# Second attention: candidates taken off each row on GpSimd, one transpose per tile on TensorE, a Newton step as the first move

### Which function is being tuned?

```python
scores = jnp.einsum('bhqd,bhkd->bhqk', q, k) / jnp.float32(np.sqrt(dh))
attn = jax.nn.softmax(scores, axis=-1)
sr = MIN_SPARSITY + (1.0 - MIN_SPARSITY) * jax.nn.sigmoid(entropy_ema - entropy_threshold)
k_keep = jnp.maximum(1, (L * (1.0 - sr)).astype(jnp.int32))
order = jnp.argsort(-attn, axis=-1)
rank = jnp.argsort(order, axis=-1)
keep = rank < k_keep[None, :, None, None]
w = jnp.where(keep, attn, jnp.float32(0.0))
w = w / (jnp.sum(w, axis=-1, keepdims=True) + 1e-10)
out = jnp.einsum('bhqk,bhkd->bhqd', w, v)
```

### What does the change do?

- GpSimd subtracts the remaining candidates from the rows in place (`keep_only`, 16 operations of 128 x 512 per sample), and TensorE turns a tile with one transpose in place of two products. A candidate tile is free once GpSimd has subtracted it, not once TensorE has turned it.
- The first move of the threshold is a damped Newton step, three small VectorE operations, with the gain and base made on GpSimd; the bounds for the later moves are made on GpSimd too (`first_ends`, nine small operations).
- VectorE counts 4 rows and ScalarE 28. All counts are compared in the units that they come in, so the operation that converted the Sign sums is gone.
- `l1_take_values`, `weighed` and `doubt` use fewer operations. A few constants are made once, in the stage before.
- The orders of all five engines are new; the new GpSimd order and the heads of the VectorE and ScalarE orders are shown, the rest is cut.

```diff
--- before.py
+++ after.py
-ROWS_DVE = 6
+ROWS_DVE = 4
...
+DAMPED = 0.85
...
-KEEP_STEPS = 22
+KEEP_STEPS = 32
...
             def start_ends(b, ph="l1_attn"):
 
-                at, step = b % 2, guesses[b % 3][:, 1, :]
+                step = guesses[b % 3][:, 1, :]
                 pool.wait_ge(start_ready.sem, start_ready(ph, b, 1))
-                first = tried[at][:, 0, :]
+                first = tried_first[b % 2][:, 0, :]
                 link(nc.gpsimd.tensor_tensor(start_step[:], first, step, ALU.mult))
-                link(nc.gpsimd.tensor_tensor(under[at][:, 0, :], first, start_step[:], ALU.subtract))
-                link(nc.gpsimd.tensor_tensor(over[at][:, 0, :], first, start_step[:], ALU.add))
-                link(nc.gpsimd.tensor_scalar(under[at][:, 1, :], aim[:], PSEUDO, None, ALU.add))
-                nc.gpsimd.tensor_scalar(over[at][:, 1, :], aim[:], -PSEUDO, None, ALU.add).then_inc(ends_ready.sem, 1)
+                link(nc.gpsimd.tensor_tensor(first_gain, start_step[:], per_count, ALU.mult))
+                link(nc.gpsimd.tensor_tensor(first_base, first_gain, aim_below, ALU.mult))
+                nc.gpsimd.tensor_tensor(first_base, first_base, first, ALU.add).then_inc(ends_ready.sem, 1)
                 pool.wait_ge(ends_ready.sem, ends_ready(ph, b, 1))
+
+            def first_ends(b, ph="l1_attn"):
+
+                at = b % 2
+                pool.wait_ge(mid_ready.sem, mid_ready(ph, b, 1))
+                first, below = tried_first[at][:, 0, :], tried_first[at][:, 1, :]
+                link(nc.gpsimd.tensor_tensor(over[at][:, 0, :], first_side, start_step[:], ALU.mult))
+                link(nc.gpsimd.tensor_tensor(over[at][:, 0, :], over[at][:, 0, :], first, ALU.add))
+                link(nc.gpsimd.tensor_tensor(under[at][:, 0, :], over[at][:, 0, :], start_step[:], ALU.subtract))
+                link(nc.gpsimd.tensor_tensor(under[at][:, 1, :], below, under_below, ALU.subtract))
+                link(nc.gpsimd.tensor_tensor(under[at][:, 1, :], under[at][:, 1, :], first_side, ALU.mult))
+                link(nc.gpsimd.tensor_tensor(under[at][:, 1, :], under[at][:, 1, :], under_below, ALU.add))
+                link(nc.gpsimd.tensor_tensor(over[at][:, 1, :], over_below, below, ALU.subtract))
+                link(nc.gpsimd.tensor_tensor(over[at][:, 1, :], over[at][:, 1, :], first_side, ALU.mult))
+                nc.gpsimd.tensor_tensor(over[at][:, 1, :], over[at][:, 1, :], below, ALU.add).then_inc(ends_ready.sem, 1)
+                pool.wait_ge(ends_ready.sem, ends_ready(ph, b, 2))
 
             def candidates(b, g, ph="l1_attn"):
 
                 if g < CANDS:
                     pool.wait_ge(kept_ready.sem, kept_ready(ph, b, g // 2 + 1))
+                else:
+                    pool.wait_ge(over_ready.sem, over_ready(ph, b, 1))
                 if b or g >= CANDS:
                     used = b * GROUPS + g - CANDS
-                    pool.wait_ge(probsT_psum.sem, probsT_psum(ph, used // GROUPS, 2 * (used % GROUPS) + 2))
+                    pool.wait_ge(rows_ready.sem, rows_ready(ph, used // GROUPS, used % GROUPS + 1))
                 for two in (slice(0, 2), slice(2, 4)):
                     at_most_g = at_most[:, 4 * g + two.start:4 * g + two.stop, :]
                     last = nc.gpsimd.tensor_tensor(cands[g % CANDS][:, two, :], group_of(b, g)[:, two, :], at_most_g, ALU.mult)
                 last.then_inc(cand_ready.sem, 1)
+
+            def keep_only(b, g, ph="l1_attn"):
+
+                pool.wait_ge(marked_ready.sem, marked_ready(ph, b, g + 1))
+                for two in (slice(0, 2), slice(2, 4)):
+                    kept = group_of(b, g)[:, two, :]
+                    last = nc.gpsimd.tensor_tensor(kept, kept, cands[g % CANDS][:, two, :], ALU.subtract)
+                last.then_inc(rows_ready.sem, 1)
...
                         front_root(n + 3)
-                    if now(n):
-                        for g in range(2, CANDS):
-                            candidates(n, g)
                     if now(n + 1):
                         start_ends(n + 1)
                     if now(n):
-                        pool.wait_ge(over_ready.sem, over_ready(ph, n, 1))
-                        if now(n + 1):
-                            pool.wait_ge(mid_ready.sem, mid_ready(ph, n + 1, 1))
-                        for g in range(CANDS, CANDS + 2):
-                            candidates(n, g)
+                        candidates(n, 2)
+                        candidates(n, 3)
+                    if now(n + 1):
+                        first_ends(n + 1)
+                    if now(n):
+                        keep_only(n, 0)
+                        keep_only(n, 1)
+                        candidates(n, 4)
+                        keep_only(n, 2)
+                        candidates(n, 5)
+                        keep_only(n, 3)
+                        candidates(n, 6)
+                        keep_only(n, 4)
+                        candidates(n, 7)
+                    if now(n + 2):
+                        guess(n + 2)
+                    if now(n):
+                        keep_only(n, 5)
+                        keep_only(n, 6)
+                    if now(n + 2):
+                        ask_start(n + 2)
+                    if now(n):
+                        keep_only(n, 7)
                     if now(n - 1):
                         add_out(n - 1)
                     if now(n + 3):
                         split_l1(n + 3)
-                    if now(n):
-                        for g in range(CANDS + 2, GROUPS):
-                            candidates(n, g)
-                    if now(n + 2):
-                        pool.wait_ge(mid_ready.sem, mid_ready(ph, n + 1, 2))
-                        guess(n + 2)
+                    if n == B - 1:
+                        wide_root("l1_ffn", 0)
...
             def l1_turn_probs(b, h, ph="l1_attn"):
                 g = h // 2
-                pe.wait_ge(marked_ready.sem, marked_ready(ph, b, g + 1))
+                pe.wait_ge(rows_ready.sem, rows_ready(ph, b, g + 1))
                 if b * H + h == 0:
                     pe.wait_ge(mod_taken, MODS[ph] + 2)
                 if b * H + h >= 2:
@@ -1719,8 +1766,7 @@
                     for k in range(T):
                         at = slice(t * S + k * P, t * S + (k + 1) * P)
                         keys = slice(k * P, (k + 1) * P)
-                        mm(pb[6 + h % 2][:, at], row_of(b, 2 * h + t)[:, keys], C("ident"), start=True, stop=False)
-                        last = mm(pb[6 + h % 2][:, at], cands[g % CANDS][:, 2 * (h % 2) + t, keys], neg_ident, start=False, stop=True)
+                        last = nc.tensor.transpose(pb[6 + h % 2][:, at], row_of(b, 2 * h + t)[:, keys], C("ident"))
...
             def l1_take_values(b, ph="l1_attn"):
-                for t in range(T):
-                    last = V_.tensor_tensor(values_of(b, t).rearrange("p (h d) -> p h d", h=H)[:, :, 0:HD],
-                                            guess_bank(b)[:, t * D:(t + 1) * D].rearrange("p (h d) -> p h d", h=H),
-                                            W(ph, "bv").rearrange("p (h d) -> p h d", h=H), ALU.add)
-                last.then_inc(qkv_ready.sem, 1)
+                V_.tensor_tensor(V[:, :, ones_at(b)].rearrange("p t (h d) -> p t h d", h=H)[:, :, :, 0:HD],
+                                 guess_bank(b)[:, 0:T * D].rearrange("p (t h d) -> p t h d", t=T, h=H),
+                                 W(ph, "bv").rearrange("p (h d) -> p h d", h=H).unsqueeze(1).to_broadcast([P, T, H, HD]), ALU.add).then_inc(qkv_ready.sem, 1)
...
-            def count_above(b, it, ph="l1_attn"):
-
-                at = b % 2
+            def count_below(b, it, ph="l1_attn"):
+
+                at = (tried if it else tried_first)[b % 2]
                 if it == 0:
                     dve.wait_ge(start_ready.sem, start_ready(ph, b, 1))
                     dve.wait_ge(probs_ready.sem, probs_ready(ph, b, (ROWS_DVE + 1) // 2))
@@ -3019,20 +3073,28 @@
                 for j in range(ROWS_DVE):
                     if j >= len(flags):
                         dve.wait_ge(link_dve, linked[0] + 1 - len(flags))
-                    link(V_.tensor_scalar(flags[j % len(flags)], row_of(b, j), tried[at][:, 0, j:j + 1], 0.0, ALU.is_gt, ALU.add,
-                                          accum_out=tried[at][:, 1, j:j + 1]))
+                    link(V_.tensor_scalar(flags[j % len(flags)], row_of(b, j), at[:, 0, j:j + 1], 0.0, ALU.is_le, ALU.add,
+                                          accum_out=at[:, 1, j:j + 1]))
+
+            def first_move(b, ph="l1_attn"):
+
+                dve.wait_ge(counts_act.sem, counts_act(ph, b, 1))
+                dve.wait_ge(ends_ready.sem, ends_ready(ph, b, 1))
+                linkup()
+                link(V_.tensor_tensor(first_side, tried_first[b % 2][:, 1, :], keep_below, ALU.is_lt))
```

(181 more changed lines are left out.)

227 lines of the change are left out of this document (79 added, 148 removed).

### Where does the old version spend its time?

How to read it: one execution, slowest core, us unless ns; L and a number is a source line. 1 busy time by engine, 2 the same in 40 slices (tenths; PEclk the granted TensorE clock), 3 DMA queues, 4 the chain that set the end, 5 groups by cost and what they waited for, 6 DMA issues and landing times.

```text
span 2124.1 us, 41004 instructions
## 1 busy us (share of the span) xinstructions
PE 1647.6 (78%) x13637; PEld 1253.1 (59%) x13638; DVE 1527.8 (72%) x4823; ACT 1111.5 (52%) x3308; POOL 918.6 (43%) x1256
## 2 busy tenths in 40 slices
PE   4878898986288888787779967636777799999946
PEld 3445676764177777777779656513443477677733
DVE  6787765546698898998885842366756678888476
ACT  2544444437887888788742523203443366666600
POOL 4434322032334444343333467677410367767520
PEclk7988999986587798898789979957987899999957
DMA  4111111003000000000000123322110000000000
GB/s 140 47 48 39 30 31 30 16 6 119 16 9 9 16 9 9 17 10 8 1 2 17 61 63 103 108 60 75 49 67 20 14 1 2 1 2 1 2 1 20
DMA packets 67315, 67.73 MB, mean 32 GB/s; under 512 B 9955, under 2 KB 58966, under 8 KB 66566
## 3 DMA queue, kind: packets, MB, share of 16 engines
q1 hardware_dynamic: 58930, 53.09, 7.7%
q0 software_dynamic: 5120, 10.50, 1.9%
q10 hardware_dynamic: 3040, 1.38, 0.2%
HBM read 30.41 MB, written 8.39 MB: 18 GB/s over the span
## 4 chain that ended last, share of the span: by engine, by line
PE 32%; DVE 26%; POOL 12%; ACT 10%; issue 10%; SPq 7%; ACTq 1%; DMA 1%; DVEq 0%; POOLq 0%
SPq L674 6%; POOL weights L1139 4%; DVE weights L3082 3%; PE bank L1529 3%; PE bank L1545 3%; ACT rope_s L4164 3%; ACT rope_c L4164 3%; PE bank L1722 2%; PE bank L2068 2%; PE bank L1723 2%; POOL weights L1147 2%; PE bank L1736 2%; DVE small L3128 2%; DVE nmax L3009 2%; PE bank L2199 1%
## 5 line engine op out<-in xcount | busy, mean ns | idle before, releaser
L2669 DVE TENSOR_REDUCE nmax<-bank 128x4 f32<-128x1024 f32 x144 | 175.9, 1221 | 58.6 <-PE bank L1309 50.9
L1736 PE MATMUL bank<-V,probsT 128*128 128x9 f32 x1024 | 131.9, 259 | 19.9 <-ACT probsT L4175 19.2
L4375 ACT ACTIVATE big<-bank,nmax 128x256 f32<-128x256 f32 x256 | 119.7, 486 | 51.9 <-DVE nmax L3685 51.8
L1736 PEld LDWEIGHTS bank<-V,probsT 128*128 128x128 f32 x1024 | 130.7, 201 | 25.9 <-ACT probsT L4175 22.8
L876 POOL TENSOR_TENSOR big<-big,rinv 128x512 f32<-128x512 f32 x128 | 132.7, 1051 | 19.1 <-DVE rinv L3691 19.1
L1722 PE MATMUL bank<-const,big 128*128 128x128 f32 x512 | 119.6, 321 | 12.0 <-DVE hid L3141 8.2
L4175 ACT ACTIVATE probsT<-bank 128x512 f32<-128x512 f32 x128 | 75.6, 597 | 96.5 <-PE bank L1723 68.3
L3992 ACT ACTIVATE feat_o<-bank 128x1024 f32<-128x1024 f32 x72 | 73.7, 1024 | 94.8 <-PE bank L1309 66.9
L3992 ACT ACTIVATE O<-bank 128x1024 f32<-128x1024 f32 x72 | 73.7, 1024 | 91.3 <-PE bank L1309 62.6
L1723 PE MATMUL bank<-silu_b,hid 128*128 128x128 f32 x512 | 114.6, 311 | 0.0
L1723 PE MATMUL bank<-silu_b,feat_o 128*128 128x128 f32 x512 | 110.9, 302 | 0.0
(11 more groups left out here) (766 smaller groups left out, 5297.2 us busy)
## 6 DMA issues: line engine op xcount, KB each, us to landing
qT<-parts SPq DMA_DIRECT2D x276, 32.0 KB
big<-V SPq DMA_DIRECT2D x192, 32.0 KB
y_rows<-weights SPq DMA_DIRECT2D x24, 256.0 KB, 2.5
big<-parts SPq DMA_DIRECT2D x180, 32.0 KB
weights<-in_weights_l_ffn SPq DMA_DIRECT2D x1, 4832.0 KB, 14.5
weights<-in_weights_l_attn SPq DMA_DIRECT2D x1, 3904.0 KB, 12.9
qT<-V SPq DMA_DIRECT2D x96, 32.0 KB
weights<-in_weights_l_ffn SPq DMA_DIRECT2D x1, 2860.0 KB, 12.6
```

The lines of the kernel that those rows point to most:

```text
L1736: last = mm(pb[1][:, t * S + h * wide:t * S + (h + 1) * wide], probsT[:, h % 2, at:at + P], values_of(b, k)[:, h * wide:(h + 1) * wide], s ...
L2669: V_.tensor_reduce(to, scored.rearrange("p (i a n) -> p i a n", i=HPG, n=n), AX.X, ALU.max, negate=True).then_inc(score_max.sem, 1)
L4375: last = nc.scalar.activation(probs3[h % PROBS3][:, t * S:(t + 1) * S], pb[h % 4][:, t * S:(t + 1) * S], ACT.Exp, bias=nmax[:, h % H, t:t ...
```

### How long did it take before?

| | before |
|---|---|
| median of 3 runs | 2124.88 us (2119.49 to 2127.95) |
| profiled execution, its own time | 2125.89 us |
| its span | 2124.1 us |
| mean granted TensorE clock | 0.852 |
| PE busy | 1647.6 us (78%) |
| DVE busy | 1527.8 us (72%) |
| ACT busy | 1111.5 us (52%) |
| POOL busy | 918.6 us (43%) |
| MAX8 of this stage, first and last start | 579.4 and 1138.3 us |

### What was expected?

ScalarE, at 66 us a step, was taken as the fuller engine; with about 6 us of waits a step takes 72 us, 5 us less. Eight steps give 40 us, the last sample 5: 2125 - 45 = 2080 us, range 2050 to 2114.

### Did it help?

New time over old: 1.0163, so slower.

The changed kernel takes 2157.43 us (median of 8 runs, 2153.2 to 2163.67) against 2123.66 us (8 runs of the kernel before beside it): ratio 1.0163, interval 1.0146 to 1.0181. It is slower by 34 us, where 2080 us was forecast.

A forecast was written before the change was run, and what follows sets the result against it.

The forecast's parts named there:

- GpSimd's added 18.6 us per step: Second attention, each step: GpSimd gets 16 operations of 1.16 us, 18.6 us, and a dozen small ones, reaching some 54 us.
- ScalarE's 66 us: Second attention, each step: ScalarE gains six Signs of 0.51 us, 3 us, and becomes the fuller engine at 66 us.
- 6 us of waits: Second attention, each step: about 6 us of waits stay on top of ScalarE's work, giving about 72 us.
- a full move: VectorE, each step: one move between bounds, about 3.2 us, gives way to three small operations of about 0.8 us.
- VectorE's saving: Second attention, each step: fewer counts, one full move less and dropped conversions save about 7 us, leaving VectorE 64.5 us.
- The way to the other side: GpSimd's subtraction before turning, ScalarE and VectorE waiting mutually at the first move: step 2 us longer, about 2140 us; slower 0.10.
- not to be the bound: Turning on TensorE: 128 products of two passes become 64 one-pass transposes; TensorE loses most but does not set the pace.
- The 5 us forecast at the end of the stage: Last sample of the second attention: its turning is no longer two products, saving some 5 us more.

### Why was the prediction wrong?

The main cause: the 16 subtractions that GpSimd now does for each sample collide with small operations of VectorE, most of which read two tensors, and cost more than the change takes off VectorE. Without the subtractions (the weights that should leave then stay in the rows) the kernel took 2119.4 us in place of 2157.4; with a GpSimd operation of about the same length that reads 13 columns in their place it took 2124.4 us. So about 33 us of the 38 are the collision itself, and some 5 us, little more than the noise, GpSimd's time and the wait for it.

- **The step that failed: GpSimd's added 18.6 us per step were booked on GpSimd alone.** The prediction brought GpSimd to 54 us, below the bound, VectorE to 64.5 us, and the step to ScalarE's 66 us and 6 us of waits, 72 us. In a step of the changed kernel, 81.7 us long, GpSimd did come to 54.3 us and ScalarE to 66.9 us; but VectorE was busy 71.5 us and ScalarE idle for 14.8 us. The 6 us of waits rest on no row: in a step of the kernel before, 78.24 us long, ScalarE was idle for 15.2 us.
- **What was missed is that VectorE's rows are not fixed numbers.** Operations with two tensors in SBUF, the memory on the chip that the engines work in (the predicated copies, the differences and products of a move, the step that masks the largest), took 0.2 us with GpSimd idle and mostly 1.0 to 1.3 us under its subtractions and multiplications. The Trainium skill, "SBUF — State Buffer", section "Who interferes with whom", says that a VectorE instruction with two SBUF inputs contends with a GpSimd instruction that reads SBUF, because its second input comes through an interface that both share. The traces agree: five operations of one move took 5.95 us together against 1.05 us with GpSimd idle, while MAX8 (411 ns) and the counts (474 ns), which read one tensor, did not change. The Trainium skill, "SBUF — State Buffer", section "SBUF: two separate sides", has the shared pair of interfaces held for the whole instruction by the one that starts first. Here that did not hold when GpSimd raised 13 columns to a power for 2.42 us: two-input operations kept their 0.23 us under it. Two tensors are not the whole condition either: one operation that multiplies a single tensor by one value per partition, 0.23 us in the kernel before, took 1.11 us under a subtraction:

```profile
L3030 DVE TENSOR_SCALAR probs<-weights,bank 128x16 f32<-128x16 f32 x1 | 1.1, 1111 | 0.0
```

- **The collision stood in the trace of the kernel before.** The prediction priced a full move by means, its dearest operation at 0.49 us. That is the mean of two of 0.19 us and one of 1.08 us, and the long one lay under a multiplication of GpSimd (start, length; GpSimd at that time, then the long one and a short one with GpSimd idle):

```profile
845.42 2.27 POOL L1123 TENSOR_TENSOR feat_o<-O,weights 128x512 f32<-128x512 f32 x2
```

```profile
846.66 1.08 DVE L3053 SCALAR_TENSOR_TENSOR small<-small 128x32 f32<-128x32 f32 x1
...
867.27 0.19 DVE L3053 SCALAR_TENSOR_TENSOR small<-small 128x32 f32<-128x32 f32 x1
```

- **VectorE's saving was real and was given back.** The forecast was about 7 us less per step. Without the subtractions VectorE's busy time per step, as a mean over the stage, went from 67.5 to 62.0 us; with them it stood at 68.8 us.
- **It was given back at the worst place.** The second move, which sets when ScalarE may go on counting, lies where GpSimd is subtracting: ScalarE waited 32.2 us for it in 450 us, 6.9 us without the subtractions, and 6.1 us for the moves of the kernel before. The way to the other side that the prediction named, with 2140 us, was GpSimd between marking and turning, and ScalarE and VectorE waiting for each other at the first move. It had the side right. The first move cost ScalarE only 9.2 us in 450; the place was the second move, the mechanism stretched operations and not a longer chain, and the size was missed.
- **TensorE was rightly said not to be the bound, but its clock was not foreseen.** With 64 passes of turning per sample in place of 256 the granted clock of the stage fell from 0.83 to 0.51 and the weighing product grew from 253 to 361 ns. This looked like the cause and is not: with one transpose per tile as the only edit (the candidates are then not taken off the rows) the kernel before became 12 us faster at the same clock, and the changed kernel with its passes of before became 41 us slower at a clock of 0.78. That is fewer passes and a lower clock together; what the clock alone costs was not measured.
- **Even without the subtractions the forecast would have missed.** 2119.4 us is 4 us under the kernel before, where 45 were forecast. VectorE lost 5.5 us of work per step, but the step only 1.3 us (74.9 to 73.6): VectorE now waits for TensorE's scores, 26.7 us in 450 us or 4.4 us a step, where it had waited 1.5 us in all. The kernel before with single transposes, at the same clock of 0.51, shows no wait of VectorE for scores, and the changed kernel with two products per tile and no subtraction, at a clock of 0.82, shows 43.2 us of it in 450 us. So the low clock alone does not make these waits. Whether the new orders make them, or a VectorE that has less to do and comes for the scores sooner, is not shown. Nor were the new orders with single transposes at the full clock had: 24 filler products per step raised the clock only to 0.55 and left the time at 2122.0 us.
- **The ends.** The 5 us forecast at the end of the stage did not come: from the last sample's doubt test to the first gather of the next stage it took 120.3 us before and 124.4 us after. The doubt test comes earlier in the new order; counted from the last sample's last count it is 127.6 and 129.3 us.

The lines that show the waits for scores (list of waits of VectorE, 600 to 1050 us: in total, times, longest), before, without the subtractions, and without them but with two products per tile:

```profile
DVE nmax L3009 <- PE bank L1707: 1.5, 1, 1.5
```

```profile
DVE nmax L3060 <- PE bank L1751: 26.7, 30, 1.6
```

```profile
DVE nmax L3061 <- PE bank L1751: 43.2, 27, 3.5
```

### What carries over to other kernels?

Work moved to GpSimd is not free for VectorE: before moving a streaming operation there, list VectorE's two-tensor operations that will run beside it, and count each at up to the length of one GpSimd operation, above all where another engine waits for their result. A mean can hide the sign of it: look at the shortest and the longest of a group before taking its mean as a price. A drop of the granted clock beside a slowdown is not yet its cause; give the passes back and see. When the fullest engine loses work, look at which engine it will wait for next.

### What was not expected of the hardware?

- Small two-tensor operations of VectorE, 0.18 to 0.23 us, took 1.07 to 1.31 us in a move under GpSimd's 128 x 512 operations, and 0.23 us under a GpSimd power of 2.42 us on 128 x 13 values: the length of the GpSimd operation alone does not tell its price.
- The collision shows on one side only. GpSimd's 128 subtractions took 1.26 to 1.29 us each and its multiplications of the same size 1.14 to 1.18 us, whatever VectorE did at the time.
- One transpose per tile in place of two products, 64 passes of turning per sample in place of 256, took the granted clock of the whole stage from 0.83 to 0.51, and still paid as the only edit: 12 us less. Filling TensorE's idle time at the head of each step with 24 products of the identity raised the clock of the stage no further than 0.55.
